# The last output of four residual layers on one core: its projection and normalisation in another order

## The diff under test

Only code behind the loops of the last layer is changed, and one step's use of PSUM. The last output is accumulated in a bank that held scores instead of a part of the bank that holds the spread reciprocals, and its statistics are taken straight from PSUM, without a copy to SBUF. On TensorE the transposes of the first half's spread reciprocals go ahead of the last lot's transposes, the transpose of the null weights and those of the second half's reciprocals go between the two remaining products with the values, and the projection begins with the null term and the first four chunks, and waits for the second half's normalisation only before the other four. ScalarE's exponential of the null logits goes ahead of its last copies; VectorE's reciprocals go ahead of its last copy, and the null weights' copy between the two normalisations.

```diff
@@ -369,6 +369,15 @@
 
             eng.wait_ge(signal, layer * UNITS + last_unit(i) + 1)
 
+        last = Step(LAYERS - 1, STEPS - 1)
+
+        def is_last(n):
+            return (n.layer, n.c) == (last.layer, last.c)
+
+        def output_bank(n):
+
+            return scores_ps[0][:, 0:DIM] if is_last(n) else misc[0][:, P:P + DIM]
+
         block = ctx.enter_context(nc.Block())
 
 
@@ -763,12 +772,12 @@
             for s in range(BEFORE_LOOP, STEPS):
                 step(LAYERS - 1, s)
 
+            null_exponentials(last, HALVES - 1)
             for i in left(T_LAG):
                 if not on_vector(i):
                     copy_probs(LAYERS - 1, i)
-            null_exponentials(Step(LAYERS - 1, STEPS - 1), HALVES - 1)
             for half in range(HALVES):
-                reciprocals_wide(Step(LAYERS - 1, STEPS - 1), half)
+                reciprocals_wide(last, half)
 
 
         @block.vector
@@ -1069,12 +1078,14 @@
 
             def output_stats(n):
                 dve.wait_ge(y_ps, n.count(1, 1))
-                dve.tensor_copy(y_sb[:], misc[0][:, P:P + DIM]).then_inc(y_sb_ready, 1)
-                dve.wait_ge(y_sb_ready, n.count(1, 1))
-                link(dve.bn_stats(y_stats[:], y_sb[:]))
+                y = output_bank(n) if is_last(n) else y_sb[:]
+                if not is_last(n):
+                    dve.tensor_copy(y_sb[:], output_bank(n)).then_inc(y_sb_ready, 1)
+                    dve.wait_ge(y_sb_ready, n.count(1, 1))
+                link(dve.bn_stats(y_stats[:], y))
                 link(dve.bn_aggr(y_mv[:], y_stats[:]))
                 dve.tensor_scalar(y_var[:], y_mv[:, 1:2], EPS, None, ALU.add).then_inc(y_var_ready, 1)
-                link(dve.scalar_tensor_tensor(out=y_c[:], in0=y_sb[:], scalar=y_mv[:, 0:1],
+                link(dve.scalar_tensor_tensor(out=y_c[:], in0=y, scalar=y_mv[:, 0:1],
                                               in1=pick(g_out, n.of_layer()), op0=ALU.subtract, op1=ALU.mult))
 
             def add_output(n):
@@ -1195,14 +1206,13 @@
             for s in range(BEFORE_LOOP, STEPS):
                 step(LAYERS - 1, s)
 
+            reciprocals(last, HALVES - 1)
             for i in left(T_LAG):
                 if on_vector(i):
                     copy_probs(LAYERS - 1, i)
-            last = Step(LAYERS - 1, STEPS - 1)
-            reciprocals(last, HALVES - 1)
-            for half in range(HALVES):
-                normalize(last, half)
+            normalize(last, 0)
             null_weights_t(last)
+            normalize(last, 1)
             output_stats(last)
             add_output(last)
 
@@ -1449,10 +1459,22 @@
             def project_output(n):
                 pe.wait_ge(o_ready, n.count(HALVES, 2))
                 pe.wait_ge(null_wt_sb, n.count(1, 1))
-                to, w = misc[0][:, P:P + DIM], pick(w_o, n.of_layer())
+                to, w = output_bank(n), pick(w_o, n.of_layer())
                 for c in range(STEPS):
                     mm(to, o_t[:, c, :], w[:, DIM * c:DIM * (c + 1)], start=(c == 0), stop=False)
                 mm(to, null_wt[:], pick(null_out, n.of_layer()), start=False).then_inc(y_ps, 1)
+
+            def project_last():
+
+                to, w = output_bank(last), pick(w_o, last.of_layer())
+                pe.wait_ge(null_wt_sb, last.count(1, 1))
+                mm(to, null_wt[:], pick(null_out, last.of_layer()), stop=False)
+                for half in range(HALVES):
+                    pe.wait_ge(o_ready, last.count(HALVES, half + 1))
+                    for c in range(4 * half, 4 * half + 4):
+                        ins = mm(to, o_t[:, c, :], w[:, DIM * c:DIM * (c + 1)], start=False,
+                                 stop=(c == STEPS - 1))
+                ins.then_inc(y_ps, 1)
 
 
             first = Step(None, 0)
@@ -1542,16 +1564,17 @@
             for s in range(BEFORE_LOOP, STEPS):
                 step(LAYERS - 1, s)
 
-            for i in left(T_LAG):
+            waiting = left(T_LAG)
+            groups = [i for i in left(AV_LAG) if last_unit(i) % GROUP == GROUP - 1]
+            for i in waiting[:-1]:
                 probs_transposed(LAYERS - 1, i)
-            for i in left(AV_LAG):
-                if last_unit(i) % GROUP == GROUP - 1:
-                    times_values(LAYERS - 1, i)
-            last = Step(LAYERS - 1, STEPS - 1)
-            for half in range(HALVES):
-                reciprocals_wide(last, half)
+            reciprocals_wide(last, 0)
+            probs_transposed(LAYERS - 1, waiting[-1])
+            times_values(LAYERS - 1, groups[0])
             null_weights_t(last)
-            project_output(last)
+            reciprocals_wide(last, 1)
+            times_values(LAYERS - 1, groups[1])
+            project_last()
 
 
 def kernel(**inputs):
```

## What the kernel has to compute

```python
def _L3_cond_ref(x, mask, g_norm, Wq, Wkv, q_scale, k_scale, null_kv, null_attn_bias, w0, b0, g0, w1, b1, g1, w2, b2, Wout, g_out):
    ...
    sim = jnp.einsum('bhid,bjd->bhij', q, k) * SCALE
    ...
    attn_bias = jnp.concatenate([null_bias, bias], axis=-1)
    sim = sim + attn_bias
    neg = -jnp.finfo(sim.dtype).max
    causal = jnp.triu(jnp.ones((n, n + 1), dtype=bool), k=2)
    sim = jnp.where(causal, neg, sim)
    ...
    attn = jax.nn.softmax(sim, axis=-1)
    out = jnp.einsum('bhij,bjd->bhid', attn, v)
    out = out.transpose(0, 2, 1, 3).reshape(b, n, HEADS * DIM_HEAD)
    return ln(out @ Wout, g_out)
...
x = x + _L3_cond_ref(x, mask_BxS_bf1, L3_cond_g_norm, ...)
```

## Baseline

| | us |
|---|---|
| median of three runs | 659.48 |
| lowest and highest of the three | 657.34, 660.0 |
| time of the profiled execution | 656.5 |
| span of the profiled execution | 654.7 |
| TensorE busy in the span | 609.8 (93%) |
| VectorE busy | 492.4 (75%) |
| ScalarE busy | 473.4 (72%) |
| granted TensorE clock, mean | 0.992 of full speed |

### One profiled run, no edit

The page is one execution under the profiler, slowest core; times in us unless marked ns, Lnnn a source line. Parts: engine busy times, 40 slices in busy tenths (PEclk is TensorE's granted clock), DMA queues, the critical chain, the costliest instruction groups (busy, mean ns, idle before and its releaser), DMA issues.

```text
span 654.7 us, 13854 instructions
## 1 busy us (share of the span) xinstructions
PE 609.8 (93%) x4190; PEld 457.8 (70%) x4190; DVE 492.4 (75%) x1759; ACT 473.4 (72%) x1345; POOL 321.6 (49%) x388
## 2 busy tenths in 40 slices
PE   6988888999999999898999999999898999999995
PEld 3556666777776777666777777777666777777774
DVE  3665478787786877888888788777898788787673
ACT  1634688777777787778876878778778886877872
POOL 3332255354344262777656556263786756636200
PEclk7998999999999999999999999999999999999999
DMA  6910407999977002400000000000000000000000
GB/s 137 252 52 2 128 3 174 174 99 232 198 92 257 2 2 93 166 2 1 1 1 2 1 2 2 2 1 2 1 6 1 6 6 2 6 6 1 6 1 8
DMA packets 26919, 34.81 MB, mean 53 GB/s; under 512 B 4816, under 2 KB 15440, under 8 KB 26848
## 3 DMA queue, kind: packets, MB, share of 16 engines
q1 hardware_dynamic: 21424, 25.01, 11.9%
q10 hardware_dynamic: 5424, 8.93, 10.6%
HBM read 25.03 MB, written 8.91 MB: 52 GB/s over the span
## 4 chain that ended last, share of the span: by engine, by line
PE 69%; ACT 12%; issue 9%; DVE 8%; SPq 1%; DMA 1%; POOL 0%; POOLq 0%; DVEq 0%; ACTq 0%
PE bank L1213 55%; PE bank L1399 11%; ACT probs L692 4%; DVE probs L1027 2%; ACT probs_t L706 2%; ACT q_stack L675 2%; PE bank L1441 1%; ACT o_t L683 1%; DVE o_t L1064 1%; ACT q_raw L666 1%; DMA bias<-in_sw_up 1%; PE bank L1447 1%; ACT xn_t L654 0%; ACT bias L617 0%; DVE neg_max L1027 0%
## 5 line engine op out<-in xcount | busy, mean ns | idle before, releaser
L1027 DVE CUSTOM_DVE_ANT_0 probs<-bank,bias,neg_null 128x128 f32<-128x128 f32 (+3 forms) x384 | 202.8, 547 | 87.9 <-PE bank L1213 82.4
L692 ACT ACTIVATE probs<-probs,neg_max 128x128 f32<-128x128 f32 (+3 forms) x384 | 215.7, 565 | 51.7 <-DVE neg_max L1027 49.9
L706 ACT COPY probs_t<-bank 128x512 f32<-128x512 f32 (+2 forms) x240 | 122.5, 512 | 73.4 <-PE bank L1399 72.2
L1213 PE MATMUL bank<-keys,q_stack 128*128 128x128 f32 (+3 forms) x384 | 153.8, 412 | 1.7 <-issue 1.3
L1399 PE MATMUL bank<-ident,probs 128*128 128x128 f32 x960 | 152.4, 273 | 1.1 <-ACT probs_t L706 0.6
L1213 PE MATMUL bank<-probs_t,values 128*64 128x256 f32 x960 | 124.6, 389 | 11.9 <-DVE o_t L1064 6.9
L1399 PEld LDWEIGHTS bank<-ident,probs 128*128 128x128 f32 x960 | 116.2, 140 | 18.9 <-issue 1.8
L1213 PE MATMUL bank<-keys,q_ones 128*128 128x128 f32 (+3 forms) x384 | 119.2, 323 | 0.0
L1213 PEld LDWEIGHTS bank<-probs_t,values 128*64 128x64 f32 x960 | 61.2, 136 | 48.8 <-issue 19.7
L1213 PEld LDWEIGHTS bank<-keys,q_stack 128*128 128x128 f32 x384 | 73.5, 191 | 29.6 <-issue 25.5
L1213 PEld LDWEIGHTS bank<-keys,q_ones 128*128 128x128 f32 x384 | 73.3, 191 | 10.8 <-issue 10.8
(11 more groups left out here) (154 smaller groups left out, 882.1 us busy)
## 6 DMA issues: line engine op xcount, KB each, us to landing
rel_bias<-m_bias ACTq DMA_DIRECT2D x2, 4096.0 KB, 47.8
bias<-rel_bias SPq DMA_DIRECT2D x2, 4096.0 KB, 14.1
bias<-in_attn_bias SPq DMA_DIRECT2D x1, 4096.0 KB, 40.3
bias<-in_attn_bias SPq DMA_DIRECT2D x1, 3072.0 KB, 29.8
bias<-in_attn_bias SPq DMA_DIRECT2D x1, 2048.0 KB, 9.7
bias<-in_attn_bias SPq DMA_DIRECT2D x1, 1024.0 KB, 10.9
w_q<-in_w_q SPq DMA_DIRECT2D x1, 1024.0 KB, 5.2
x_res<-in_x SPq DMA_DIRECT2D x2, 256.0 KB, 6.7
```

Of the source, the lines that this page charges most:

```text
L692: act.activation(probs[:, i % RING, cols], probs[:, i % RING, cols], ACT.Exp, bias=neg_max[:, s % BATCH, h:h + 1], scale=-1.0, accum_out=s ...
L706: act.copy(probs_t[:, i % T_RING, 0:n * w], probs_t_bank[i % 2][:, 0:n * w]).then_inc(copied_scalar, 1)
L1027: dve.tensor_tensor_reduce(probs[:, i % RING, cols], scores_ps[i % 2][:, cols], part[:, h, :], -1.0, neg_null[:, s % BATCH, h:h + 1], ALU. ...
L1213: return pe.matmul(to, stationary, moving, start=start, stop=stop, skip_group_check=True)
```

## Measured

The edit hardly moved the run time (-0.38%).

The kernel with the change takes 657.0 us (median of 19 runs, 653.89 to 658.15), the kernel before, over as many runs, 659.48 us (656.45 to 661.71): ratio 0.9962, 95% interval 0.9946 to 0.9977, so 2.5 us or 0.4% faster (1.5 to 3.6 us).

A forecast was written before the change was run, and what follows sets the result against it. Behind the last lot no engine is full and one dependent chain sets the end. Statistics start near 648.8 instead of 650.90, about 2.1 us earlier, less 0.1 us for new hand-over waits: 657.4 us, range 655.3 to 659.2.

The forecast's parts named there:

- What is removed is the idle stretch of 1.85 us: Behind the last lot: TensorE's near-idle time between the products with the values and the projection, 646.26 to 648.11, goes.
- The first normalisation, the null weights and the second half's reciprocals lie under the products, the second normalisation under the first half of the projection: New order at the end: the second normalisation, half of 1.29 us, is covered by about 1.2 of the projection's 2.47 us.
- The copy goes too, 0.32 us: After the projection: VectorE's copy of its output, which holds the statistics back by 0.32 us, leaves the path.
- The null exponential, 0.22 us, is added: On ScalarE: the null exponential now stands ahead of the copy the last lot's transposes wait for, adding 0.22 us.
- 0.1 us for new waits at the hand-overs: Between engines at the end: 0.1 us taken off the gain of about 2.1 us for new waits.
- TensorE's work end to end at 6.94 us: From some 641.85 us: products 3.67, transposes 0.55 and 0.25, projection 2.47, so the statistics start near 648.8.
- TensorE keeps strict order, and a late null weight or ScalarE copy brings the idle time back: Strongest opposite case: second product or projection waits, 1.85 us return, 0.22 stays, about 660.0 us; slower given 0.04.
- 2 us would not show as over 0.5%: Whole kernel: 2.0 us are 0.3% of the time; faster by over 0.5% given 0.17, within 0.5% 0.79.

## Review

### Why the prediction was right, and where a term was off

**The main cause.** The change was forecast to take 2.0 us off, to 657.4 us; it measured 657.0 us, 2.5 us off, and 2.37 us off the tail in the trace (from the start of VectorE's logits of the last lot to the end of the last addition to the residual, 13.93 us before and 11.56 after). The main cause, 2.04 of the 2.37 us, is that TensorE no longer stands idle between its products with the values and the last projection; nearly all of the rest is the copy of the output that is gone. The runs show it:

| order of the end | projection starts, us into the tail | tail, us |
|---|---|---|
| before | 9.32 | 13.93 |
| changed, but TensorE's order as before | 9.32 | 13.60 |
| changed, without the interleaving of the transposes | 8.73 | 13.01 |
| changed, without the split of the projection | 8.21 | 12.49 |
| changed, but the null exponential and the reciprocals in their old places | 7.28 | 11.57 |
| changed | 7.28 | 11.56 |

From the projection's start to the statistics it is 2.50 us in every changed kernel (2.51 in one) and 2.79 before, the copy included; from there to the end 1.78 us, and 1.82 before. So the 2.37 us are 2.04 of an earlier projection, 0.29 of the copy that is gone, and 0.04 behind it.

**"What is removed is the idle stretch of 1.85 us": right.** With TensorE's order put back and all else changed, the tail was 13.60 us, 2.04 more, 1.76 us between the last transposes and the projection were back, and the time, at like granted clock, was only 0.2 to 0.7 us under that of the kernel before. The rest of the 2.04 is TensorE's work ahead of the projection, 4.40 us instead of 4.69, mostly as half of the reciprocals' transposes left it, less a start that is 0.10 us later: 1.85 + 0.29 - 0.10.

**"The first normalisation, the null weights and the second half's reciprocals lie under the products, the second normalisation under the first half of the projection": right, and both are needed.** The interleaving alone saves 13.60 - 12.49 = 1.11 us, the split alone 0.59, together 2.04, which is 0.34 more than the sum. Each one ends at a wait that the other removes: without the split TensorE waits 0.86 us for the second normalisation; without the interleaving its first projection instruction waits for the null weights, which stand on VectorE behind the first normalisation.

**"The copy goes too, 0.32 us": right.** The step measured 0.29 us (2.79 - 2.50).

**"The null exponential, 0.22 us, is added": the term that was sized too large.** In the forecast's sum the products started 0.28 us later than before, these 0.22 and 0.06 for which it names no source; by the traces they start 2.88 us into the tail instead of 2.78, 0.10 later. The row of that exponential says 0.19 us, but ScalarE's next copy starts 0.10 us after it (642.88, 642.98): the row of a short instruction overlaps its neighbours, and what it costs a queue is the distance from start to start. The Trainium skill's page "ScalarE: Activation LUTs", section "What ACT_TABLE_LOAD costs", says that back-to-back activations overlap by about 93 ns; the trace agrees, 0.19 - 0.10 = 0.09 us. With that exponential and VectorE's reciprocals back behind the copies the last lot's transposes come 0.10 us earlier, and the end does not move: GpSimd's spread of the late reciprocals then ends 4.77 us into the tail, just before TensorE takes it up, and the second product starts at 5.40 us in both.

**"0.1 us for new waits at the hand-overs": did not come.** The forecast's sum had TensorE's work end to end at 6.94 us, and it measured 6.90, from the first product at 644.25 to the statistics at 651.15, with no wait in its rows. Inside it two errors cancel in part: the null weights' transpose took 0.12 us from start to start instead of 0.25, the two products 3.75 instead of 3.67. The two terms, 0.18 of the start of the products and 0.1 of the hand-overs, make most of the difference between 2.0 us and the 2.37 of the trace.

**"TensorE keeps strict order, and a late null weight or ScalarE copy brings the idle time back": did not happen.** VectorE's copy of the null weights ended at 646.72 and was wanted at 648.65, 1.9 us later; ScalarE's last copy ended at 647.47, 1.4 us before the normalisation that reads it. Narrower was the margin of that normalisation itself: it ended at 649.52, some 0.5 us before TensorE came to the four chunks that need it (an estimate: half-way through the row of 2.05 us from 649.06).

**The size against the noise.** The forecast that 2 us would not show as over 0.5% held: it was 0.4%. Part of the spread has a cause that the traces show: in the profiled execution of the changed kernel the same code ran 2.36 us later after 24 us of the program than in that of the kernel before, at a granted clock of 0.66 instead of 0.81 from 10 to 25 us.

### What to carry to other kernels

At the end of a program no next tile covers the latency. Where one engine needs the answer of another to a small step, issue that step ahead of long work of the engine that will wait, and start an accumulation with the terms that are ready. Try both together: here each alone kept a wait that the other removes. Measure such a change inside its own stretch, from an event just ahead of it: a gain of 2.4 us in 660 was hidden in the span by 2.4 us lost to a lower clock elsewhere. Charge a short instruction by the distance from its start to the next one's, not by its row.

### What of the hardware had not been expected

VectorE read the projection from PSUM as fast as a copy of it in SBUF. Two lines of the view of one tile, after (line, engine, operation, output<-input and count, then least, median and longest duration in ns):

```profile
L1085 DVE BATCH_NORM_STATS2 y_stats<-y_sb x23: 294/295/296, 102.3 to 636.8; 128x6 f32<-128x128 f32 x23
L1085 DVE BATCH_NORM_STATS2 y_stats<-bank x1: 299/299/299, 651.1 to 651.1; 128x6 f32<-128x128 f32 x1
```

So leaving out the copy cost 4 ns in the statistics. The Trainium skill's page "VectorE: DVE Perf Modes", section "The TRN2 errata — SBUF-src ops pay a fixed extra latency per instruction", has a fixed term of 58 cycles for a source in SBUF and 120 for one in PSUM; at its 0.96 GHz the difference would be some 65 ns, an estimate from that page, which adds that its row for SBUF falls short of a measured single operation. Here the measurement decides: 4 ns.

Where the clock falls early in the program decides some 2.5 us. In both profiled executions TensorE's granted clock from 10 to 15 us was 0.50 to 0.52, the lower of its two levels (1.2 of 2.4 GHz), after a wait of about 3 us for its inputs (3.26 and 2.65). In that of the kernel before it was then 0.94 from 15 to 20 us and 1.00 from 20 to 25. In that of the changed kernel it was 0.80 and 0.66: it rose later, stood at 1.00 from 18 to 20 us and fell again to 0.50 from 21 to 23, though TensorE's rows from 12.11 to 25 us have no wait behind the first. With TensorE's order put back, in an execution of the same mean clock (0.987), it was 0.96 from 15 to 25 us, and the low stretch came from 84 to 91 us, at 0.51. The Trainium skill's page "TensorE: Matmul & The Clock Gate", section "Part 1: The HAM clock gate (the "warmup" mystery)", names these two levels and puts the rise down to activity; the levels are those of these rows, but what made the clock fall again in one execution and not in the other no run here isolates.

The chain of waits misleads at this end. Three lines of its view of after (start, duration, what):

```profile
643.84 0.62 POOL r_b L542
644.46 7.44 issue
651.90 0.59 POOLq L187
```

It follows GpSimd's own queue back to the spread of the reciprocals, over 7.44 us of "issue". With the reciprocals late this copy ended 1.68 us later in the tail (4.77 instead of 3.09), and the end stayed where it was (11.57 and 11.56 us): it was not on the path.
